# A two-layer kernel: the delta rule's first token by copies, its last outputs on VectorE, and the layer border in another order

### What does this kernel compute?

```python
def step(S, inp):                                  # delta rule, S0 = 0
    q_t, k_t, v_t, b_t = inp
    pred = einsum('bhk,bhkv->bhv', k_t, S)
    S = S + b_t[..., None, None] * (k_t[..., None] * (v_t - pred)[..., None, :])
    return (S, einsum('bhk,bhkv->bhv', q_t, S))
...
z = rmsnorm(u, pre_norm_w) @ in_proj_w.T           # layer 1
x2, x1, v = split(conv3(z) + short_b)              # 3 taps for each channel
y = (longconv(x1 * v, h) + x1 * v * D_skip) * x2
...
logits = hidden_states @ gate_w.T + gate_b         # layer 1's router
```

### Which lines change?

- Token 0 of the delta rule: with the identity as the state, the prediction of the map's columns is the key itself, so `first_miss` copies the key, negates the value, spreads the outer product, and takes 1 from its diagonal; the matmul that starts the state needs no identity any more. `seed` and its fills go. In TensorE's order the two updates of token 0 now stand among the last pieces of group 1's projection and its turns.
- Token 31: its products with the query are made by VectorE from the state in PSUM.
- The values of a group are scaled before its queries; group 1's sums, roots and scales come a token later.
- The expert loop goes over to the chunk states after 16 tiles and not 17; both groups of head means use bank 5; TensorE waits later for the last expert rows.
- Layer 1's border: statistics of all tiles before the first normalisation, ScalarE's second roots ahead of the loop over the tiles or in it, the gate's logits inside that loop in bank 7, and the turns of the gated values in one bank (6) and not two.

```diff
-STATES_AT = 16
+STATES_AT = 15
...
+            def first_miss(hf):
+
+                k = k_tm[:, hf * 64:(hf + 1) * 64].rearrange("p (h k) -> p h k", k=HD)
+                v.tensor_copy(pred_of(hf)[:, :, 0:HD], k).then_inc(s(f"k_product{hf}"), 1)
+                dve.wait_ge(s(f"k_product{hf}"), 1)
+                v.tensor_scalar(pred_of(hf)[:, :, HD:J], value_of(0, hf), -1.0, None, ALU.mult).then_inc(s(f"missing{hf}"), 1)
+                dve.wait_ge(s(f"missing{hf}"), 1)
+                link(v.tensor_tensor(half(outer, hf), over_j(kb_tm[:, hf * 64:(hf + 1) * 64]),
+                                     pred_of(hf).unsqueeze(3).broadcast_to([P, H // 2, J, HD]), ALU.mult))
+                own = outer[:, hf * HALF:(hf + 1) * HALF].rearrange("p (h n) -> p h n", n=J * HD)[:, :, 0:64:9]
+                v.tensor_scalar(own, own, 1.0, None, ALU.subtract).then_inc(s(f"outer{hf}"), 1)
...
-            for t in range(T):
+            dve.wait_ge(s("first_scaled"), 1)
+            first_miss(LO)
+            first_miss(HI)
+            for t in range(1, T):
...
-                if t % ST == 0 and t // ST + 1 < NS:
+                if t == 1 or (t >= ST and t % ST == 0 and t // ST + 1 < NS):
                     norm_sums(t // ST + 1)
...
+            def last_outputs(hf):
+                dve.wait_ge(s(f"state_copied{hf}"), T)
+                dve.wait_ge(s("out_summed"), T - 2)
+                for n in range(2):
+                    out = by_k[(T - 1) % 2][:, :, n, hf * 64:(hf + 1) * 64].rearrange("p k (h j) -> p h j k", j=HD)
+                    q = qv[:, (T - 1) * 2 * P + hf * 64:(T - 1) * 2 * P + (hf + 1) * 64].rearrange("p (h k) -> p h k", k=HD)
+                    last = v.tensor_tensor(out, half(state, hf)[:, :, n * HD:(n + 1) * HD, :],
+                                           q.unsqueeze(2).broadcast_to([P, H // 2, HD, HD]), ALU.mult)
+                last.then_inc(s("last_products"), 1)
+
+            last_outputs(LO)
+            last_outputs(HI)
...
-                elif n == 4:
+                elif n == 5:
                     dve.wait_ge(s("std_ready"), 4)
                     invert_std(first_tiles)
                     second_var(first_tiles)
-                elif n == 5:
-                    dve.wait_ge(s("std_ready"), 5)
-                    second_std(first_tiles)
-                    for m in range(FIRST):
-                        normalise(TURN_ORDER[m], tA, tG).then_inc(s("xn_ready"), 1)
             link(last)
             mean_var(middle_tiles)
+            dve.wait_ge(s("std_ready"), 5)
+            second_std(first_tiles)
+            for m in range(FIRST):
+                normalise(TURN_ORDER[m], tA, tG).then_inc(s("xn_ready"), 1)
...
-            square_o(4)
             roots(0)
+            square_o(5)
...
             spread_taps(0)
+            root(some_tiles(rstd, False), some_tiles(var, False), eps5, (s("var_ready"), 6), s("std_ready"))
             act.wait_ge(s("wo0_done"), NS)
...
             for n in range(NS + 2):
+                if n == 2:
+                    root(some_tiles(rstd2, False), some_tiles(var, False), eps6, (s("var_ready"), 7), s("std_ready"))
...
-                if n == FIRST:
-                    root(some_tiles(rstd, False), some_tiles(var, False), eps5, (s("var_ready"), 6), s("std_ready"))
-                    root(some_tiles(rstd2, False), some_tiles(var, False), eps6, (s("var_ready"), 7), s("std_ready"))
...
-            for n in range(3):
-                project0(1, n, taps4)
-            for n in range(3):
-                turn0(1, n)
+            project0(1, 0, taps4)
+            project0(1, 1, taps4)
             pe.wait_ge(s("xnT_ready"), NS)
+            project0(1, 2, (0, 1))
...
-                    if t == 0:
-                        t_.matmul(state[:, c:c + SC], lhsT=ident, rhs=seed[:, c:c + SC], start=True, stop=True)
                     last = t_.matmul(state[:, c:c + SC], lhsT=F["nident"], rhs=outer[:, c:c + SC],
-                                     start=False, stop=True, skip_group_check=True)
+                                     start=t == 0, stop=True, skip_group_check=True)
...
-            for t in range(T):
-                if t >= 1:
+            update(0, LO)
+            project0(1, 2, (2, 3))
+            turn0(1, 0)
+            turn0(1, 1)
+            update(0, HI)
+            turn0(1, 2)
+            beside(0, 0)
+            beside(0, 1)
+            for t in range(1, T):
+                if t >= 2:
                     update(t - 1, HI)
...
-                    pe.wait_ge(s("y0_gated"), 2 * NT)
                     mean(4)
                     mean(5)
...
+                if n == 6:
+                    pe.wait_ge(s("hid0_ready"), FS * NT)
+                    pe.wait_ge(s("y0_biased"), NT)
...
             pe.wait_ge(s("oT_ready"), NS + 2)
+            pe.wait_ge(s("y0_gated"), 2 * NT)
...
-                if i >= 2:
-                    pe.wait_ge(s("xv_ready"), i - 1)
+                if i >= 1:
+                    pe.wait_ge(s("xv_ready"), i)
                 for j in range(ST):
-                    last = t_.transpose(ps[6 + i % 2][:, (ST - 1 - j) * P:(ST - j) * P],
+                    last = t_.transpose(ps[6][:, (ST - 1 - j) * P:(ST - j) * P],
...
+                if 1 <= n <= NS:
+                    i = TURN_ORDER[n - 1]
+                    pe.wait_ge(s("xnT_ready"), NS + n)
+                    for t in range(i * ST, (i + 1) * ST):
+                        last = t_.matmul(ps[7][:, t * E1:(t + 1) * E1], lhsT=tC[:, t * P:(t + 1) * P], rhs=V["gateT"],
+                                         start=True, stop=True)
+                    if n == NS:
+                        last.then_inc(s("gate1_done"), 1)
                 if n >= GATED_AT:
                     turn_gated(n - GATED_AT)
-
-            def gate_logits(t0, t1):
...
-            pe.wait_ge(s("xnT_ready"), NS + NS)
-            gate_logits(0, T // 2)
-            turn_gated(NS - 4)
-            gate_logits(T // 2, T).then_inc(s("gate1_done"), 1)
-            for i in range(NS - 3, NS):
+            for i in range(NS + 2 - GATED_AT, NS):
                 turn_gated(i)
...
-            for t in range(T + 1):
+            for t in range(T):
                 if t >= 1:
                     outputs(t - 1, LO)
                     outputs(t - 1, HI)
```

More of the change, by code:

```diff
@@ L189, in two_layers @@
         by_k = [q.rearrange("p (k n f) -> p k n f", k=HD, n=2) for q in q_prod]
-        seed = copies[1]
         last_copy = copies[(T - 1) % 2]
@@ L522, in by_key @@
             def by_key(t, hf):
-                if t == 0:
[L525 to L528, removed]
+                dve.wait_ge(s(f"state{hf}"), t)
+                v.tensor_tensor(half(k_prod, hf), half(state, hf), over_j(k_tm[:, t * P + hf * 64:t * P + (hf + 1) * 64]),
                                 ALU.mult).then_inc(s(f"k_product{hf}"), 1)
@@ L557, in _ @@
                 predict(t, HI)
-                if t % ST == 0 and t // ST + 1 < NS:
+                if t == 1 or (t >= ST and t % ST == 0 and t // ST + 1 < NS):
                     norm_sums(t // ST + 1)
-                elif t % ST == 1 and t // ST + 1 < NS:
+                elif t == 2 or (t >= ST and t % ST == 1 and t // ST + 1 < NS):
                     norm_scales(t // ST + 1)
@@ L727, in _ @@
             link(v.tensor_tensor(brt[:, 0:T * E1].rearrange("p (t e) -> p t e", e=E1),
-                                 ps[4][:, 0:T * E1].rearrange("p (t e) -> p t e", e=E1),
+                                 ps[7][:, 0:T * E1].rearrange("p (t e) -> p t e", e=E1),
                                  M["gateb_row"].unsqueeze(1).broadcast_to([P, T, E1]), ALU.add))
@@ L946, in _ @@
                     copy_state(t - 1, HI)
-                if r == 0 and g - 1 < NS:
-                    if g - 1 >= 2:
-                        take_qkv(g - 1, 2)
+                if t == 1:
+                    norm_roots(1)
+                if r == 0 and g - 1 >= 2 and g - 1 < NS:
+                    take_qkv(g - 1, 2)
                     norm_roots(g - 1)
@@ L1004, in roots @@
                 act.wait_ge(s("o_meaned"), 4 * g + 4)
-                a.activation(tK[:, 3072 + g * SC:3072 + (g + 1) * SC], ps[5 - g][:], ACT.Sqrt,
+                a.activation(tK[:, 3072 + g * SC:3072 + (g + 1) * SC], ps[5][:], ACT.Sqrt,
                              bias=eps6).then_inc(s("oroot_ready"), 1)
@@ L1018, in _ @@
                     square_o(j - STATES_AT - 3)
-            square_o(4)
             roots(0)
+            square_o(5)
             bias_out(NT - 1)
             gate_out(NT - 2)
-            square_o(5)
             gate_out(NT - 1)
@@ L1062, in take_xv @@
                 a.activation(xv_tm[:].rearrange("p (n t) -> p t n", t=T)[:, T - (i + 1) * ST:T - i * ST, :],
-                             ps[6 + i % 2].rearrange("p (t n) -> p t n", t=ST), ACT.Copy).then_inc(s("xv_ready"), 1)
```

(32 more changed lines are left out.)

### What does the profiler show before the change?

One profiled execution on the slowest core, in us unless ns is written; L12 is line 12 of the kernel. 1 busy time (PEld: TensorE's weight loads), 2 busy tenths in 40 slices (PEclk: granted clock), 3 DMA queues, 4 the chain that ended last, 5 costly groups with the idle time before them and its releaser, 6 DMA issues.

```text
span 804.7 us, 9617 instructions
## 1 busy us (share of the span) xinstructions
PE 727.0 (90%) x3328; PEld 475.1 (59%) x3328; DVE 506.1 (63%) x815; ACT 381.5 (47%) x665; POOL 420.9 (52%) x366
## 2 busy tenths in 40 slices
PE   2999999998999777799999976588999999998997
PEld 1646455555555344588899735247785556556665
DVE  7468999999999999079443648694875100011342
ACT  1453644353554423487745234464545564454331
POOL 1036699978899999845532375232046334554000
PEclk9999999999999999999999757696899999999999
DMA  8000002005000102955620121000000000000011
GB/s 336 1 0 1 0 2 105 0 1 172 14 21 17 61 20 77 244 164 172 189 84 1 40 123 28 0 1 1 1 1 1 0 1 1 0 1 1 27 39 40
DMA packets 25679, 40.00 MB, mean 50 GB/s; under 512 B 10840, under 2 KB 18904, under 8 KB 25184
## 3 DMA queue, kind: packets, MB, share of 16 engines
q1 hardware_dynamic: 23136, 35.16, 13.8%
q0 software_dynamic: 2496, 4.24, 1.6%
HBM read 31.45 MB, written 11.91 MB: 54 GB/s over the span
## 4 chain that ended last, share of the span: by engine, by line
PE 68%; DVE 18%; POOL 5%; issue 5%; ACT 3%; DMA 1%; DVEq 0%; POOLq 0%; ACTq 0%
PE ps L1208 7%; PE state L1277 6%; PE state L1355 5%; PE state L1365 5%; PE ps L1406 4%; POOL tI L1789 4%; DVE ps L535 4%; PE state L1612 3%; PE state L1606 3%; PE state L1619 3%; DVE tK L542 3%; PE ps L1628 3%; DVE tK L528 3%; PE state L1668 3%; PE ps L1659 3%
## 5 line engine op out<-in xcount | busy, mean ns | idle before, releaser
L1789 POOL TENSOR_TENSOR tI<-tJ,tDE 128x512 f32<-128x512 f32 x128 | 161.2, 1294 | 37.9 <-ACT tJ L925 37.3
L1277 PE MATMUL state<-tK,fx 128*128 128x512 f32 x256 | 127.6, 620 | 18.1 <-DVE tK L542 17.3
L925 ACT ACTIVATE tJ<-state 128x1024 f32<-128x1024 f32 x64 | 65.4, 1023 | 104.1 <-DVE tK L528 100.8
L1208 PE MATMUL ps<-tC,wt 128*128 128x512 f32 x192 | 95.0, 616 | 1.3 <-DVE tC L428 0.9
L1277 PEld LDWEIGHTS state<-tK,fx 128*128 128x128 f32 x256 | 45.6, 192 | 79.8 <-DVE tK L542 40.8
L528 DVE TENSOR_TENSOR tK<-state,tFG 128x1024 f32<-128x1024 f32 x62 | 75.2, 1214 | 6.7 <-PE state L1277 6.0
L535 DVE TENSOR_REDUCE ps<-tK 128x128 f32<-128x1024 f32 x64 | 78.3, 1224 | 1.1
L542 DVE TENSOR_TENSOR tK<-tFG,ps 128x1024 f32<-128x1024 f32 x64 | 77.7, 1214 | 1.1
L1290 PEld LDWEIGHTS ps<-fx,tI 128*128 128x128 f32 x512 | 57.4, 141 | 24.2 <-issue 23.9
L1880 POOL TENSOR_TENSOR tK<-tJ 128x512 f32<-128x512 f32 x28 | 34.6, 1268 | 62.0 <-PE ps L1628 54.4
L1290 PE MATMUL ps<-fx,tI 128*128 128x128 f32 x512 | 61.3, 273 | 6.0 <-POOL tI L1789 2.6
(11 more groups left out here) (276 smaller groups left out, 1448.5 us busy)
## 6 DMA issues: line engine op xcount, KB each, us to landing
tBH<-experts SPq DMA_DIRECT2D x12, 514.5 KB, 4.2
tDE<-experts SPq DMA_DIRECT2D x11, 514.5 KB, 4.4
xs<-blank SPq DMA_DIRECT2D x1, 2990.0 KB, 16.2
tBH<-xs SPq DMA_DIRECT2D x1, 2080.0 KB, 9.3
tA<-x SPq DMA_DIRECT2D x4, 512.0 KB, 6.7
tA<-x SPq DMA_DIRECT2D x1, 2048.0 KB, 7.5
tJ<-maps SPq DMA_DIRECT2D x2, 1024.0 KB, 10.1
tBH<-y SPq DMA_DIRECT2D x1, 2048.0 KB, 7.5
```

The lines of the kernel that those rows point to most:

```text
L925: a.activation(copies[t % 2][:, hf * HALF:(hf + 1) * HALF], state[:, hf * HALF:(hf + 1) * HALF], ACT.Copy).then_inc(s(f"state_copied{hf}"), 1)
L1208: last = t_.matmul(ps[5 + n if g < 2 else 5][:], lhsT=fold0[:, tap * 3 * P + n * P:tap * 3 * P + (n + 1) * P], rhs=tC[:, g * SC + tap * P: ...
L1277: last = t_.matmul(state[:, c:c + SC], lhsT=F["nident"], rhs=outer[:, c:c + SC], start=False, stop=True, skip_group_check=True)
L1789: last = g.tensor_tensor(out, half(copies[t % 2], hf)[:, :, n * HD:(n + 1) * HD, :], q.unsqueeze(2).broadcast_to([P, H // 2, HD, HD]), ALU ...
```

### What were the times without the change?

| | |
|---|---|
| median of 3 runs | 805.07 us (804.16 to 807.06) |
| the profiled execution: its time, span | 806.56 us, 804.7 us |
| busy PE, DVE, ACT, POOL | 727.0, 506.1, 381.5, 420.9 us |
| chain that ended last | PE 68%, DVE 18%, POOL 5%, issue 5%, ACT 3%, DMA 1% |
| granted TensorE clock, mean | 0.942 of full speed |

### What did the forecast say?

The prediction took the change to act at three borders, each with another bound: the first token, the last token and the layer border. Terms 3.5 + 2 + 5 + 4.5 = 15 us gave 790 us, between 782 and 798.

### Did it help?

New time over old: 1.0054, so slower.

| | before | after |
|---|---|---|
| median of 20 runs each | 804.90 us | 809.61 us |
| ratio to the kernel before, 95% interval | | 1.0054 (1.0042 to 1.0066) |
| span of the profiled execution | 804.7 us | 809.1 us |

What follows compares the result with a forecast made beforehand.

Steps and rivals of the forecast that it cites:

- The expert loop leaving one tile earlier moves work; I count nothing: Expert loop's change-over to the chunk states: one tile earlier moves work without removing it, counted as no gain.
- strongest other way: Early arrival at chunk states, late first tile and single bank eat the token gains: 811 us; slower was given 0.04.
- Its prices (3.9, 3 and 6 us): TensorE a tile early at the chunk states, late first tile delaying layer 2's border loop, single bank stringing out turns.
- the gains at the tokens (5.5 us): First and last token of the delta rule: forecast gains of 3.5 us and 2 us.
- a late first tile: Border the prediction calls layer 2's: the first normalised tile comes later and delays the loop by 3 us.
- the single bank: Border the prediction calls layer 2's: one bank for the gated values strings the last turns out by 6 us.
- the term of 3.5 us: First token: VectorE could gain 6 us or more; TensorE's own work and gaps limit the gain to 3.5 us.
- the forecast 2 us: Last token: TensorE no longer waits for GpSimd's products but must finish token 30's turn first; 2 us gained.
- the 5.5 and 9.5 of the forecast: Forecast gains: 5.5 us at the first and last tokens, 9.5 us at the layer border.
- 0.69 was taken from another row: Last token: VectorE was said to need about 0.69 us for a product of this size, citing a profile row.
- 5 us by earlier taps: Layer border: with statistics first and the root ahead of the loop, taps may start at 512, not 517.48; 5 us.
- 4.5 us by covering the gate's logits: Layer border: logits holding 10.1 us of TensorE are covered inside the loop VectorE paces; 4.5 us counted.

### Why was the prediction wrong?

**The main cause.** The change gains at layer 1's border and at token 0, but two of its side effects take more than that. Going over to the chunk states after 16 tiles costs 8.7 us (with 17 tiles again the kernel took 800.88 us and not 809.61), and scaling group 1 behind the routing costs 6.9 us (with the scaling ahead of it, 802.72 us). With both undone the kernel took 793.55 us, 1.5% below the kernel before: the forecast was 790 us, and these two losses, 16.1 us together, are most of the 19.6 us that it missed.

**"The expert loop leaving one tile earlier moves work; I count nothing" is the step that failed.** TensorE had met the chunk states without a wait before: they were sorted at 397.35 (396.66 + 0.69) and TensorE came at 398.27. There was 0.9 us to spare, so a tile of 3.9 us taken away in front of them had to become idle time, and it did: 5.88 us, 3.0 for the tile less the margin, and nearly all the rest because the states themselves came 2.7 us later (399.37 for 396.66). But this wait is the smaller part of the 8.7 us: with 17 tiles it is 1.48 us, and the output projection begins only 2.7 us earlier. The larger part comes behind it. The tile that moved was also the last one, so the expert rows came back at 482.39 us and not at 473.24; GpSimd's filter products then ran beside VectorE's statistics, and the stretch from the output projection to the long convolution took 73.2 us where it takes 67.4 with 17 tiles. The prediction named the 3.9 us as part of its strongest other way, and gave that too small a chance: the margin was in the trace of the kernel before, in rows that the prediction didn't read. That this way's 811 us lies near the measured 809.61 is luck. Its prices (3.9, 3 and 6 us) less the gains at the tokens (5.5 us) add up to about 812.5 us, and two of them, for a late first tile and for the single bank, did not show: the new border gained 10.1 us.

**Token 0: right at the place, and then lost.** The forecast took 3.5 us. VectorE began token 1 7.0 us earlier, and at token 4 only 0.5 us were left, since it stood 4.50 us for group 1's scaling. The prediction read the new first token and not what the move of the sums, roots and scales by a token does to the group behind it: the scaling came to stand behind products with the query and the routing in GpSimd's order, and GpSimd was busy there without a gap (77.86 to 83.90 us). The wait also took TensorE to half its clock (granted 0.55 in 86 to 92 us, against 1.00 in the same stretch with the scaling ahead), so that four update matmuls took 3.78 us and not 1.98. With the scaling ahead, the last state was copied from 319.61 us, 4.2 us before the kernel before's 323.80: then the term of 3.5 us holds.

The Trainium skill's page "TensorE: Matmul & The Clock Gate" says in Part 1 that the array runs throttled unless activity releases it. This trace agrees: the half clock follows TensorE's 5.24 us without work, and without that idle time the clock stays at 1.00 in the same stretch.

**The last token: the size was right, the path was not.** The last turn started at 329.53 us, 3.95 us behind the start of the last state's copy, and 6.02 us before (329.82 less 323.80), so the forecast 2 us are there. But the transfer of the maps followed the copy's own path: it was read back from 333.98 us, 8.4 us behind the copy's start, and 8.0 before (331.84 less 323.80). The chunk states gained nothing, and what TensorE gained there turned into a longer wait for them. With both losses undone TensorE still stood 2.16 us before them, and the eight matmuls that came next took 3.65 us (granted clock 0.57 in 396 to 400 us) where the kernel before took 1.97. The last state's copy was 4.1 us ahead of the kernel before there (319.68 for 323.80), the output projection only 2.1 (483.12 for 485.20). So the 12.1 us that are gained with both losses undone are about 2 us from the tokens and 10 at the border, and not the 5.5 and 9.5 of the forecast. A product of this size on VectorE took 1.0 us out of PSUM with its output spread, where 0.69 was taken from another row.

**Layer 1's border: right.** Forecast were 5 us by earlier taps and 4.5 us by covering the gate's logits. With both losses undone and only the border's order, roots, logits and banks set back, the kernel took 803.68 us and not 793.55, so they are worth 10.1 us. In the kernel after, first tap to first turns of the long convolution takes 41.1 us (525.48 to 566.61) and took 45.3 (517.48 to 562.74): that is the logits' part. The taps' part doesn't show there, since the held-up statistics take it: first tap minus start of the output projection is 32.0 us, 32.3 before, 27.3 with GpSimd's products cut to one (494.13 to 521.43), and 27.1 with both losses undone (483.12 to 510.22).

**The small operations.** With GpSimd's eight products cut to one (seven eighths of the filter's entries left out), VectorE's operations on 16 columns took 0.18 us again and not 0.96, so it was these products that held them up. The kernel then took 807.64 us, only 2 to 3 us less. The early change-over costs more than this at the border, and the traces show most of the rest: TensorE came back to its full clock later in the first tiles (four matmuls took 3.62 us for 1.88 with 17 tiles), VectorE's taps waited 1.5 us for their results, and the third tile came 1.6 us later. Why the clock came back later is not shown.

The Trainium skill's page "SBUF — State Buffer", under "Who interferes with whom", says that VectorE and GpSimd share a port pair as an exclusive lock, and that a VectorE instruction with two SBUF inputs contends there with a GpSimd instruction that reads SBUF, as one in a 2-port mode does. The trace agrees: the slow operations start 1.0 us apart, GpSimd's pace, and where the products stood before (484.50 to 492.53) they met `bn_stats` and additions out of PSUM, which have one SBUF input and took 0.87 and 0.69 us there as elsewhere.

### What carries over to other kernels?

Before work is moved from one side of a wait to the other, read the margin at that wait in the trace: when the data was ready and when the engine came. A gain in a pipeline of groups has to be followed to the next place where a group hands over; here the engine orders of GpSimd at token 3 decided over a gain made at token 0. When several edits come in one change, a stretch-by-stretch table of shifts tells which of them paid, and undoing each alone shows whether the losses add.

### What did the runs show of the hardware?

Six small VectorE operations took 0.96 us each, five times their 0.18, while GpSimd ran fp32 products of 512 columns out of SBUF; with these products cut to one they took 0.17 to 0.19 us. VectorE's `bn_stats` (0.87 us for four) beside the same products kept its time. And a wait of 5.24 us on TensorE cost more than itself: the four matmuls behind it took 3.78 us for 1.98, and at the chunk states, behind 5.88 us without work, eight transposes took 1.97 us for 1.04. With 17 tiles two shorter pauses stood there: behind 1.48 us the transposes took 1.09, and behind another 1.50 us eight matmuls took 3.65 us (granted clock 0.58 in 404 to 408 us), where eight of this size took 1.89 just before.
